# Projection, residual add, layer norm and router logits as one stage

## The edit

Projection, residual add, statistics, norm, transposes and logits become one stage, `project_norm`, for all four layers. TensorE projects tile t, turns tile t - 7 and makes the logits of tile t - 9. VectorE adds, takes statistics, and aggregates them by groups of four tiles; ScalarE takes the square roots of a group; POOL normalizes in place of VectorE and writes the kept rows directly, so that ScalarE copies the transposes alone. The gate constants are asked for at the start of this stage, and the stream and the normalized rows leave in four pieces each. In layer 2 the projection is no longer transposed: POOL multiplies the kept rows of the first norm by D and adds them to `h`, 8 tiles beside the first norm, 9 beside the state space, 5 in the new stage; for this the first norm keeps its rows. A buffer of the start is reused, and in layer 1's attention the scores of the next batch are issued ahead of the shifted scores of this one.

```
+            if skip is not None:
+                @block.gpsimd
+                def _(pool):
+                    skip.add(pool, 0, kept)
...
-                        nc.scalar.activation(keep[:, t, :], xn[s][:, :], ACT.Copy)
+                        nc.scalar.activation(keep[:, t, :], xn[s][:, :], ACT.Copy).then_inc(kept, 1)
...
+class Skip:
...
+    PARTS = ((0, 8), (8, 17), (17, NT))
...
+    def add(self, pool, part, kept=None):
+        nc, h = self.core.nc, self.core.h
+        if part == 0:
+            pool.wait_ge(self.inputs.ready, self.inputs.total)
+        for t in range(*self.PARTS[part]):
+            if kept is not None:
+                pool.wait_ge(kept, t + 1)
+            if t >= 2:
+                pool.wait_ge(self.added, t - 1)
+            nc.gpsimd.tensor_tensor(self.scaled[:, t % 2, :], self.xn[:, t, :], self.inputs.skip[:, :], ALU.mult).then_inc(self.made, 1)
+            pool.wait_ge(self.made, t + 1)
+            nc.gpsimd.tensor_tensor(h[:, t, :], h[:, t, :], self.scaled[:, t % 2, :], ALU.add).then_inc(self.added, 1)
...
+GROUPS = ((0, 4), (4, 8), (8, 12), (12, 16), (16, 20), (20, NT))
+LAG = 7
...
+def project_norm(core, name, srcT, K, inputs, later, keep=None, rows=None, routed=None, skip=None):
...
+            @block.sync
+            def _(sp):
+                for i in later:
+                    i.ask(sp)
+                if rows is not None:
+                    for p, (first, end) in enumerate(PIECES):
+                        sp.wait_ge(added, end)
+                        sp.dma_start(rows.stream[:, first:end, :], h[:, first:end, :]).then_inc(rows.stream_out, 16)
+                        if p:
+                            first, end = PIECES[p - 1]
+                            sp.wait_ge(xn_ready, end)
+                            sp.dma_start(rows.normed[:, first:end, :], keep[:, first:end, :]).then_inc(rows.normed_out, 16)
+                    first, end = PIECES[-1]
+                    sp.wait_ge(xn_ready, end)
+                    sp.dma_start(rows.normed[:, first:end, :], keep[:, first:end, :]).then_inc(rows.normed_out, 16)
...
+                def project(t):
                     if t >= S:
                         pe.wait_ge(added, t - S + 1)
                     for k in range(K):
-                        last = nc.tensor.matmul(py[t % S][0:TT, 0:D], srcT[:, k, rows], w[:, k, :], start=(k == 0),
+                        last = nc.tensor.matmul(py[t % S][0:TT, 0:D], srcT[:, k, t * TT:(t + 1) * TT], w[:, k, :], start=(k == 0),
                                                 stop=(k == K - 1))
                     last.then_inc(y_done, 1)
-            if bias:
-                @block.gpsimd
-                def _(pool):
+                def turn(t):
+                    pe.wait_ge(xn_ready, t + 1)
+                    if t >= 3:
+                        pe.wait_ge(xT_ready, t - 2)
+                    for k in range(KD):
+                        last = nc.tensor.transpose(tp[t % 3][:, k * TT:(k + 1) * TT], xn(t)[:, k * P:(k + 1) * P],
+                                                   core.ident[0:TT, 0:TT])
+                    last.then_inc(tp_ready, 1)
+                def logits(t):
+                    pe.wait_ge(xT_ready, t + 1)
+                    for k in range(KD):
+                        last = nc.tensor.matmul(routed.logits[0:TT, t * E:(t + 1) * E], xT[:, k, t * TT:(t + 1) * TT],
+                                                routed.rw[:, k, :], start=(k == 0), stop=(k == KD - 1))
+                    return last
+                pe.wait_ge(inputs.ready, inputs.total)
+                for t in range(NT + LAG + 2):
+                    if t < NT:
+                        project(t)
+                    if 0 <= t - LAG < NT:
+                        turn(t - LAG)
+                    if routed is not None and t - LAG >= 2:
+                        if t - LAG == 2:
+                            pe.wait_ge(routed.ready, routed.total)
+                        last = logits(t - LAG - 2)
+                if routed is not None:
+                    last.then_inc(routed.logits_done, 1)
...
+            @block.gpsimd
+            def _(pool):
+                def normalize(t):
+                    g = group_of(t)
+                    if t == GROUPS[g][0]:
+                        pool.wait_ge(rs, g + 1)
+                    if keep is None and t >= S:
+                        pool.wait_ge(tp_ready, t - S + 1)
+                    nc.gpsimd.tensor_scalar(xn(t), h[:, t, :], mv[:, t, 0:1], rstd[:, t:t + 1], ALU.subtract, ALU.mult).then_inc(xn_ready, 1)
+                if skip is not None:
+                    skip.add(pool, 2)
+                if bias is not None:
                     pool.wait_ge(inputs.ready, inputs.total)
-                    for t in range(NT):
+                for t in range(NT + LAG):
+                    if bias is not None and t < NT:
                         nc.gpsimd.tensor_tensor(h[:, t, :], h[:, t, :], bias[:, :], ALU.add).then_inc(biased, 1)
+                    if t >= LAG:
+                        normalize(t - LAG)
...
+                def deviation(g):
+                    first, end = GROUPS[g]
+                    act.wait_ge(var, g + 1)
+                    nc.scalar.activation(rstd[:, first:end], rstd[:, first:end], ACT.Sqrt).then_inc(sd, 1)
+                deviation(0)
+                for t in range(NT):
+                    act.wait_ge(tp_ready, t + 1)
+                    nc.scalar.activation(xT[:, :, t * TT:(t + 1) * TT], tp[t % 3][:, 0:KD * TT].rearrange("p (k n) -> p k n", k=KD),
+                                         ACT.Copy).then_inc(xT_ready, 1)
+                    g = group_of(t)
+                    if t == GROUPS[g][0] + 1 and g + 1 < len(GROUPS):
+                        deviation(g + 1)
...
+                def add(t):
+                    if bias is not None:
+                        dve.wait_ge(biased, t + 1)
+                    if skip is not None:
+                        dve.wait_ge(skip.added, t + 1)
+                    dve.wait_ge(y_done, t + 1)
+                    nc.vector.tensor_tensor(h[:, t, :], py[t % S][0:TT, 0:D], h[:, t, :], ALU.add).then_inc(added, 1)
+                def take_stats(t):
+                    dve.wait_ge(added, t + 1)
+                    nc.vector.bn_stats(core.st[:, t, :], h[:, t, :]).then_inc(stats, 1)
+                def variances(g):
+                    first, end = GROUPS[g]
+                    dve.wait_ge(stats, end)
+                    for t in range(first, end):
+                        nc.vector.bn_aggr(mv[:, t, :], core.st[:, t, :]).then_inc(aggr, 1)
+                    dve.wait_ge(aggr, end)
+                    nc.vector.tensor_scalar(rstd[:, first:end], mv[:, first:end, 1], EPS, None, ALU.add).then_inc(var, 1)
+                def invert(g):
+                    first, end = GROUPS[g]
+                    dve.wait_ge(sd, g + 1)
+                    nc.vector.reciprocal(rstd[:, first:end], rstd[:, first:end]).then_inc(rs, 1)
+                for t in range(NT + 3):
                     if t < NT:
+                        add(t)
+                    if 1 <= t <= NT:
+                        take_stats(t - 1)
+                    if t - 2 in ENDS:
+                        variances(ENDS.index(t - 2))
+                    if t - 3 in ENDS:
+                        invert(ENDS.index(t - 3))
...
+                        if i % 2 == 0 and exists(b + 1):
+                            scores(b + 1, i // 2)
                         if exists(b):
                             shifted(b, i)
-                        if i % 2 == 0 and exists(b + 1):
-                            scores(b + 1, i // 2)
...
-                if xn is not None:
-                    sp.dma_start(rows.normed[:, :, :], xn[:, :, :]).then_inc(rows.normed_out, 16)
                 preload(sp)
-                if xn is not None:
-                    sp.wait_ge(rows.normed_out, 16)
+                if rows is not None:
+                    sp.wait_ge(rows.normed_out, 16 * len(PIECES))
...
+            skip = Skip(core, r, project, xn)
+            layernorm(core, "ln2", [states, project], keep=xn, skip=skip)
+            hsT = r.sb("hsT", [64, 1, T])
+            state_space(core, hsT, states, skip)
+            project_norm(core, "o2", hsT, 1, project, [mlp, chosen], keep=xn, rows=rows, skip=skip)
...
+            heads, project = CausalInputs(core, r, "attn3", True), ProjectInputs(core, r, "project3", KD, "W_o3")
+            layernorm(core, "ln3", [heads, project], reload=restored(core))
+            oT = r.sb("oT", [P, KD, T])
+            causal_attention(core, "attn3", oT, True, heads)
+            chosen.logits = late.ps("logits")
+            project_norm(core, "o3", oT, KD, project, [chosen], keep=xn, rows=rows, routed=chosen)
```

(187 more changed lines are left out.)

1 line of the change is left out of this document (removed).

## The program it belongs to

```
h = concat([tokens(x), txt], 1)                      # 16 x 165 rows of 256
h = h + mixer(norm(h));        h = h + experts0(norm(h))   # layer 0
h = h + attention(norm(h));    h = h + experts1(norm(h))   # layer 1
h = h + state_space(norm(h));  h = h + experts2(norm(h))   # layer 2
h = h + causal(norm(h));       h = h + experts3(norm(h))   # layer 3

norm(x) = (x - mean(x)) / sqrt(var(x) + 1e-5)        # over the last axis
mixer, attention, causal end in   y @ w_o            # mixer adds a bias
state_space ends in               hs @ C.T + D * x   # D * x is the skip term
experts begin with                logits = x @ router_w, top 2 of 8, gates
```

## Baseline

| | us |
|---|---|
| median of 3 runs | 2961.48 (2959.57 to 2961.83) |
| the profiled execution | 2950.02 |
| its span | 2948.2 |
| TensorE matmuls busy | 2574.8 (87%) |
| VectorE busy | 1383.1 (47%) |
| ScalarE busy | 969.3 (33%) |
| POOL busy | 539.0 (18%) |

### One profiled run, no edit

One profiled execution on the slowest core, in us unless ns is written; L12 is line 12 of the kernel. 1 busy time (PEld: TensorE's weight loads), 2 busy tenths in 40 slices (PEclk: granted clock), 3 DMA queues, 4 the chain that ended last, 5 costly groups with the idle time before them and its releaser, 6 DMA issues. The chain is left out here.

```text
span 2948.2 us, 56824 instructions
## 1 busy us (share of the span) xinstructions
PE 2574.8 (87%) x17892; PEld 2106.8 (71%) x17893; DVE 1383.1 (47%) x3645; ACT 969.3 (33%) x3003; POOL 539.0 (18%) x438
## 2 busy tenths in 40 slices
PE   5899999769999589998799989699995999997697
PEld 3566667659999556665788758599994777775596
DVE  5544444241111366663566650411114888886411
ACT  2211111113444223332222224143333666563232
POOL 2000002023333132320000000333331111110232
PEclk9999999859999799996799979699997999998598
DMA  5000000154322300000100020533222000001552
GB/s 138 5 0 0 0 0 0 40 166 122 66 36 34 69 1 2 2 2 2 44 0 0 2 56 0 169 94 95 36 35 59 1 0 0 0 0 40 158 152 60
DMA packets 84330, 124.33 MB, mean 42 GB/s; under 512 B 15247, under 2 KB 70430, under 8 KB 83700
## 3 DMA queue, kind: packets, MB, share of 16 engines
q1 hardware_dynamic: 60948, 93.51, 10.8%
q0 software_dynamic: 22640, 29.17, 5.9%
q10 hardware_dynamic: 640, 0.30, 0.1%
HBM read 94.14 MB, written 33.60 MB: 43 GB/s over the span
## 5 line engine op out<-in xcount | busy, mean ns | idle before, releaser
L2295 ACT ACTIVATE ffn_hid<-ffn_ph,ffn_b 128x128 f32<-128x128 f32 x872 | 320.2, 367 | 493.6 <-PE ffn_ph L2275 434.0
L2275 PEld LDWEIGHTS ffn_ph<-ffn_xbT,moe_w 128*128 128x128 f32 x3488 | 413.1, 195 | 11.1 <-issue 5.6
L2275 PE MATMUL ffn_ph<-ffn_xbT,moe_w 128*128 128x128 f32 x3488 | 414.1, 278 | 4.4 <-issue 3.1
L2282 PE MATMUL ffn_py<-moe_w,ffn_hid 128*128 128x256 f32 x1744 | 394.5, 379 | 0.0
L2282 PEld LDWEIGHTS ffn_py<-moe_w,ffn_hid 128*128 128x128 f32 x1744 | 322.9, 190 | 39.4
L2244 POOL DMA_INDIRECT hd_dram<-ffn_yb,ffn_put x109 | 173.4, 1591 | 338.8 <-DVE ffn_yb L2320 335.5
L1637 ACT ACTIVATE attn_pr<-attn_sc,attn_nb 82x165 f32<-82x165 f32 (+1 forms) x512 | 198.7, 389 | 23.0 <-PE attn_pt L1551 16.7
L2316 DVE TENSOR_TENSOR ffn_ya<-ffn_py,moe_b 128x256 f32<-128x256 f32 x109 | 46.3, 424 | 329.2 <-PE ffn_py L2282 329.2
L2308 DVE COPY ffn_xbT<-ffn_pt 128x256 f32<-128x256 f32 x112 | 47.5, 424 | 321.7 <-PE ffn_pt L2266 319.7
L2007 POOL TENSOR_TENSOR gates_values<-gates_hot,gates_idv 120x561 f32<-120x561 f32 x12 | 29.8, 2487 | 746.4 <-DVE gates_hot L2129 746.4
L2235 POOL DMA_INDIRECT ffn_xb<-xnd_dram,ffn_take x115 | 118.8, 1033 | 231.3 <-DVE ffn_take L2309 192.2
(11 more groups left out here) (313 smaller groups left out, 4355.6 us busy)
## 6 DMA issues: line engine op xcount, KB each, us to landing
moe_w<-in_W_dram SPq DMA_DIRECT2D x48, 1024.0 KB, 7.9
hd_dram<-h SPq DMA_DIRECT2D x3, 2640.0 KB, 15.1
xnd_dram<-rows_xn SPq DMA_DIRECT2D x3, 2640.0 KB, 15.1
moe_b<-in_b_dram SPq DMA_DIRECT2D x24, 128.0 KB, 8.4
h<-hd_dram SPq DMA_DIRECT2D x4, 720.0 KB, 7.0
out_dram<-hd_dram SPq DMA_DIRECT2D x1, 2640.0 KB, 10.0
h<-hd_dram SPq DMA_DIRECT2D x4, 600.0 KB, 11.7
ffn_xb<-xnd_dram,ffn_take POOLq DMA_INDIRECT x115, 2.8
```

The lines of the kernel that those rows point to most:

```text
L2275: last = nc.tensor.matmul(ph[m % 4][:, 0:SB], w1[s][:, k, m * P:(m + 1) * P], xbT[:, k, :], start=(k == 0), stop=(k == KD - 1))
L2282: last = nc.tensor.matmul(py[:, 0:D], hid[:, m, :], w2[s][:, m, :], start=(m == 0), stop=(m == KF - 1))
L2295: nc.scalar.activation(hid[:, m, :], ph[m % 4][:, 0:SB], func, bias=b1[:, ds((WS * i + s) * KF + m, 1)]).then_inc(h_ready, 1)
```

## Timing with the edit

Faster: a run takes 1.6% less time than it did.

| | us |
|---|---|
| before, median of 4 runs | 2960.53 (2951.58 to 2961.83) |
| after, median of 4 runs | 2911.59 (2903.66 to 2919.47) |
| ratio | 0.9841, 95% interval 0.9806 to 0.9876 |

What follows compares the result with a forecast made beforehand. TensorE was to pace the merged stages, VectorE layer 2's. Savings of 23 + 12 + 25 + 13 = 73 us, the constants' wait included, gave 2890 us, 8 in 10 between 2868 and 2920.

Steps and rivals of the forecast that it cites:

- Layer 0, 23 us forecast: Layer 0, projection to gates: TensorE sets the pace, with six projection matmuls (2.6 us) a tile; 100 to 77 us.
- Layers 1 and 3, 12 and 25 us forecast: Projection to gates, paced by TensorE: layer 1 from 52 to 40 us, layer 3 from 65 to 40.
- POOL's normalization: In the merged stage: estimated from POOL's 716 ns bias add, 16 us for 22 tiles, staying below TensorE's work.
- Layer 2, 13 us forecast: VectorE, about 1 us a tile, paces the new stage: 49 to 30 us, less 6 lost to ScalarE's kept rows and POOL's skip.
- The new order of the scores: Layer 1's attention: taken as neutral because TensorE binds there; called the widest part of the range.
- The strongest way to slower: Waits between four-tile groups leave TensorE gaps, its clock falls to half, and the kernel ends near 2985 us; slower 0.04.
- The 127 and 60: Stage times for 22 tiles at half clock: 127 us in layer 0, 60 in layer 1 and 60 in layer 3.
- The 1.47 us a tile forecast: TensorE's tile in layers 1 and 3: 0.87 us projection, about 0.4 transposes, about 0.2 logits.

## Afterwards

### Why the prediction came out as it did

The forecast was 2890 us, 73 less than before, within 2868 to 2920; measured were 2911.6, 49 less. The largest single cause of the gain is the wait for the gate constants, which stood in one queue behind the 2640 KB store of the stream: with those requests alone moved ahead of the store, and nothing overlapped, the kernel took 29.4 us less (ratio 0.9893, 0.9851 to 0.9935). The scores' order in layer 1's attention gave some 7. What is left, some 12 us by these times, is the overlap with all that it costs, a good quarter of the 44 that the forecast had beside the constants (73 less 29). The stages of the traces leave it less still, 7.7 us (259.7 with the requests moved alone, 252.0 with the whole change): beside the kernel with only the requests moved, the whole change wins 10.6 us in layer 0, 2.7 in layer 1 and 5.0 in layer 3, and loses 10.6 in layer 2.

- **Layer 0, 23 us forecast, 21.8 measured.** TensorE sets the pace there, as was said: six matmuls, the transposes and the logits take 3.2 us a tile, and POOL's 1.9 us (bias add and normalization) fit below it. The stage went from 99.4 to 77.6 us at a clock of 0.94.
- **Layers 1 and 3, 12 and 25 us forecast, 4.1 and 17.6 measured.** The step that failed is POOL's normalization: its price, and that it was counted as hidden because 22 tiles of it are less than TensorE's work. The price was taken from POOL's add of two tiles, 716 ns; it took 1219 ns, where VectorE had taken 411. The 22 tiles still make only 26.5 us beside TensorE's 40, but they were not hidden: TensorE projects only seven tiles ahead of its transposes and waits for the first tile of each group, 0.75 us, so that a group took 6.94 us where four tiles at TensorE's own 1.49 us make 6.0. With the normalization put on VectorE, where it took 406 ns, that wait was 0.16 us, and the two stages fell from 47.3 and 47.1 to 42.4 and 43.0 us, where 40 was the forecast. The rest of the gap, some 2 to 3 us in each, was not taken apart; in layer 3 of that kernel TensorE was granted 0.52 for the first 5.2 us and 0.50 for the last 5.8, where the forecast had counted the full clock.
- **Layer 2, 13 us forecast, 5.3 lost.** Here two sizes were wrong. The new stage was to take 30 us, paced by VectorE, and took 46.6: VectorE was busy for 19.7 us of them, and TensorE, granted 0.51 of its clock (near 1.2 GHz), needed 1.73 us a tile. With the normalization on VectorE the stage took 39.6 us at 0.53, and without the skip term 44.6 at 0.52, so neither alone lowers the clock; what would raise it was not tried. The first norm and the state space lost 7.2 us where 6 were expected: leaving the skip out brought back 3.8; that the remaining 3.4 go with ScalarE's second copy per tile is argued, not shown.
- **The new order of the scores, taken as neutral because TensorE binds.** TensorE has 64 us without a matmul in the 388 of that stage, and the new order leaves 57; over seven traces the old has 63.5 to 64.2, the new 56.4 to 57.1. The busy share of the stage had said "bound"; the idle rest was large enough to win from.
- **The strongest way to slower.** It held that waits between the groups would drop the clock to half, to 127 us in layer 0 and 60 in layers 1 and 3. Layer 2 did run at 0.51, but that the waits brought it there is not shown: it had 0.53 with the normalization on VectorE. In layers 1 and 3 the clock stayed at 1.00 from group to group, with a wait of 0.75 us in each, and fell to 0.50 only in the tail, after TensorE had waited 1.95 us for the last six tiles (0.86 over the stage); layer 0 had 0.94. The 127 and 60 do not follow from the forecast's own costs, either: doubled, 3.2 and 1.47 us a tile make 141 and 65 for 22 tiles.

The 1.47 us a tile forecast for layers 1 and 3 came out (1.49 from tile to tile within a group), though not by its terms: four of the logits' matmul records, read as two tiles, are one tile. From start to start in layer 3, projection, transposes and logits took 0.94, 0.21 and 0.34 us, where 0.87, 0.4 and 0.2 were forecast.

The measured terms add up: 21.8 + 4.1 + 17.6 - 5.3 = 38.2 us from the stages and 7 from the attention are 45, beside 49 measured (36.7 to 57.4). A term that was counted as nothing made good a fifth of what the others fell short; that the time came out as near as it did is in that part luck.

On POOL the Trainium skill (GPSIMD Engine Reference, section Engine selection) puts elementwise work of one input on POOL at roughly line rate and that of two inputs at about twice VectorE's time. Here the traces differ: the operation of one tile with two values per partition took 1219 ns, 3.0 times VectorE's 411, and longer than POOL's own add of two tiles (720 ns). The measurement decides.

### What to carry to other kernels

Before stages are merged, ask what the stage behind waits for: small loads queued behind a large store held TensorE for 12.6 and 13.9 us in two layers, and moving two lines won 29 of the 49 us. Price an operation that changes engines by a row of that operation on that engine (another operation of the same shape was off by a factor of 1.7), and ask who waits for its first tile: a sum that fits below another engine's is not yet hidden. Where a stage's length follows its granted clock, compare its idle time (length less busy), which stayed within 0.7 us for each order of the scores, while the length moved by 11 us in the old order and by 15 in the new.

### What the runs showed of the hardware

- On POOL, subtract and multiply with two values per partition on 120x256 in float32 takes 1219 ns (1209 to 1234 over 88), against 720 ns for an add of two tiles of the same shape; on VectorE it takes 406.
- The same attention stage, with the same instructions in the same order, took 380.5 us at a granted clock of 0.90 in one execution (of the kernel with the normalization on VectorE) and 391.9 at 0.87 in another (of the kernel after). TensorE's matmul time in it moved from 324.0 to 334.8 us, its time without a matmul by 0.6.
